# A feed-forward stage whose eight weights arrive while its first batch is computed, instead of ahead of it

### Which function is being tuned?

```python
B, T, D, INNER = 16, 256, 512, 2048          # float32 throughout
hidden = out + residual                      # (B, T, D), the stage's input x4
y = layer_norm(hidden, ln2_w, ln2_b)         # over D
y = gelu(y @ fc_w + fc_b, approximate=True)  # fc_w (512, 2048)
y = y @ proj_w + proj_b                      # proj_w (2048, 512)
return hidden + y
```

### What does the change do?

`mlp` no longer calls `load_weights`. The sync engine issues the loads of x for batches 0 and 1 first, and then the eight weights through two staging tiles, now in the order fc0, pj0, fc1, pj1, fc2, pj2, fc3, pj3. The waits for all eight weights are gone; in the first batch TensorE waits, ahead of every second unit, for the one weight that it is about to use. ScalarE and VectorE split weights 0 to 2 at the end of turn 0, behind the preparation of batch 0, weights 3 and 4 behind unit 1 of the first batch, 5 and 6 behind unit 3, and 7 behind unit 5. The low part is made by `tensor_tensor` instead of `scalar_tensor_tensor`, and the staging tiles stay allocated through the stage. The other stages and the later batches have the instructions that they had.

```diff
@@ mlp: tiles
-                ws = load_weights(ctx, "F", [(f"fc{i}", fc[:, i * D:(i + 1) * D]) for i in range(4)]
-                                  + [(f"pj{i}", pj[i * D:(i + 1) * D, :]) for i in range(4)], wlo)
+                wld, whi = sig.two("F_wld"), sig("F_whi")
+                stage = [ctx.enter_context(nc.sbuf_tensor(f"F_stage{i}", [P, KC, D], F32, side="right")) for i in range(2)]
+                wsrc = [src for i in range(4) for src in (fc[:, i * D:(i + 1) * D], pj[i * D:(i + 1) * D, :])]
+                ws = [pair(ctx, f"w_{n}{i}", [P, KC, D]) for i in range(4) for n in ("fc", "pj")]
+                SPLIT_AT = {1: (3, 4), 3: (5, 6), 5: (7,)}
@@ sp_program
-                    SP.wait_ge(*wlo(8))
-                    SP.wait_ge(*vec(4))
                     for b in range(B):
                         if b >= 2:
                             SP.wait_ge(*out(NT * (b - 1)))
                         SP.dma_start(x[b % 2][:, :, :], tokens(x_in, b)).then_inc(*ld_x[b % 2].inc())
+                        if b == 1:
+                            for i in range(8):
+                                if i >= 2:
+                                    SP.wait_ge(*wlo(i - 1))
+                                SP.dma_start(stage[i % 2][:, :, :], wsrc[i].rearrange("(c p) n -> p c n", p=P)).then_inc(*wld[i % 2].inc())
@@ pe_program
-                    PE.wait_ge(*wlo(8))
                     def up_part(b, n):
                         ...
+                        if b == 0 and n % 2 == 0:
+                            PE.wait_ge(*wlo(n + 1))
                         ...
-                            w, q = ws[m // 4], m % 4
+                            w, q = ws[m // 4 * 2], m % 4
                     def down_part(b, n):
                         ...
-                        w = ws[4 + n // 2]
+                        if b == 0 and n % 2 == 0:
+                            PE.wait_ge(*wlo(n + 2))
+                        w = ws[n // 2 * 2 + 1]
@@ act_program
-                    ACTE.wait_ge(*wlo(8))
                     ACTE.wait_ge(*vec(4))
+                    def split_weight(i):
+                        ACTE.wait_ge(*wld[i % 2](i // 2 + 1))
+                        ACTE.activation(ws[i][0][:, :, :], stage[i % 2][:, :, :], ACT.Copy).then_inc(*whi.inc())
                                 ACTE.activation(hp[n % NH][0][:, :, :], hf[n % 2][:, :, :], ACT.Copy).then_inc(*hi_h.inc())
+                            if b == 0:
+                                for i in SPLIT_AT.get(n, ()):
+                                    split_weight(i)
                             ...
                             ACTE.activation(aTp[f % 2][0][:, :, :], aT[:, :, :], ACT.Copy).then_inc(*hi_a.inc())
+                        if c == 0:
+                            for i in range(3):
+                                split_weight(i)
@@ dve_program
-                    DVE.wait_ge(*wlo(8))
+                    def split_weight(i):
+                        DVE.wait_ge(*whi(i + 1))
+                        DVE.tensor_tensor(ws[i][1][:, :, :], stage[i % 2][:, :, :], ws[i][0][:, :, :].bitcast(F32),
+                                          ALU.subtract).then_inc(*wlo.inc())
                                 DVE.tensor_tensor(hp[n % NH][1][:, :, :], hf[n % 2][:, :, :], hp[n % NH][0][:, :, :].bitcast(F32),
                                                   ALU.subtract).then_inc(*lo_h.inc())
+                            if b == 0:
+                                for i in SPLIT_AT.get(n, ()):
+                                    split_weight(i)
                             ...
                                 norm_apply(x[f % 2], xn, nst, f, rstd, nrm)
+                        if c == 0:
+                            for i in range(3):
+                                split_weight(i)
@@ pool_program
-                    POOL.wait_ge(*wlo(8))
                     POOL.wait_ge(*vec(4))
```

### Where does the old version spend its time?

One profiled execution on the slowest core, in us unless ns is written; L12 is line 12 of the kernel. 1 busy time (PEld: TensorE's weight loads), 2 busy tenths in 40 slices (PEclk: granted clock), 3 DMA queues, 4 the chain that ended last, 5 costly groups with the idle time before them and its releaser, 6 DMA issues. The chain is left out here.

```text
span 4784.4 us, 68948 instructions
## 1 busy us (share of the span) xinstructions
PE 4022.5 (84%) x24992; PEld 3265.9 (68%) x24992; DVE 2554.3 (53%) x5804; ACT 1772.0 (37%) x4451; POOL 2492.5 (52%) x2090
## 2 busy tenths in 40 slices
PE   5989986787589998989985688858988884999999
PEld 4777775776466666666663576747777763999998
DVE  4666764222267777787875444436666663122121
ACT  3666663222112222222222222226666663333332
POOL 2766763111168888888886344416676761111110
PEclk8999998888788999898986788879999996999999
DMA  4454442112244445454443211134444432000000
GB/s 120 112 125 120 116 121 84 54 57 66 74 108 122 135 117 135 124 131 119 139 111 114 72 53 49 45 98 107 111 112 114 118 94 95 27 19 27 18 27 18
DMA packets 312930, 431.54 MB, mean 90 GB/s; under 512 B 69808, under 2 KB 217776, under 8 KB 312592
## 3 DMA queue, kind: packets, MB, share of 16 engines
q1 hardware_dynamic: 305680, 401.96, 31.7%
q0 software_dynamic: 6912, 25.17, 1.3%
HBM read 267.64 MB, written 58.72 MB: 68 GB/s over the span
## 5 line engine op out<-in xcount | busy, mean ns | idle before, releaser
L1292 POOL TENSOR_TENSOR C_V<-C_S,C_rT 128x1024 f32<-128x1024 f32 x256 | 552.4, 2158 | 125.5 <-DVE C_S L1228 125.3
L657 POOL TENSOR_SCALAR E_s<-E_s,E_rsum 128x256 f32<-128x256 f32 x512 | 471.8, 938 | 225.1 <-DVE E_rsum L631 225.1
L657 POOL TENSOR_SCALAR A_s<-A_s,A_rsum 128x256 f32<-128x256 f32 x512 | 467.9, 931 | 232.0 <-DVE A_rsum L631 230.3
L1888 DVE TENSOR_TENSOR F_hp_lo<-F_h,F_hp_hi 128x512 fp32r<-128x512 f32 x128 | 88.6, 692 | 496.5 <-ACT F_hp_hi L1863 496.3
L1228 DVE TENSOR_TENSOR_SCAN C_S<-bank,C_K 128x512 f32<-128x512 f32 x256 | 310.9, 1214 | 47.7 <-POOL C_K L1302 38.4
L455 ACT ACTIVATE A_s<-A_s,A_smin 128x256 f32<-128x256 f32 x512 | 256.1, 501 | 208.6 <-DVE A_smin L545 198.4
L455 ACT ACTIVATE E_s<-E_s,E_smin 128x256 f32<-128x256 f32 x512 | 256.1, 501 | 206.4 <-DVE E_smin L545 197.1
L1217 DVE TENSOR_TENSOR C_V<-C_V,vbank 128x1024 f32<-128x1024 f32 x256 | 308.0, 1203 | 18.8 <-DMA C_V<-act_vT 18.6
L1302 POOL TENSOR_TENSOR C_K<-C_V 128x508 f32<-128x508 f32 x256 | 273.6, 1069 | 55.3 <-DVE C_V L1217 55.2
L954 PE MATMUL bank<-C_V,C_gather 128*32 128x256 f32 x2048 | 187.1, 430 | 87.7 <-DVE C_yT L1236 64.2
L545 DVE CUSTOM_DVE_ANT_0 E_s<-vbank,E_mb 128x256 f32<-128x256 f32 x512 | 194.4, 416 | 65.8 <-PE vbank L350 65.7
(11 more groups left out here) (390 smaller groups left out, 12620.4 us busy)
## 6 DMA issues: line engine op xcount, KB each, us to landing
C_V<-act_vT SPq DMA_DIRECT2D x256, 512.0 KB
A_Qs<-A_QKp_hi SPq DMA_DIRECT2D x128, 128.0 KB, 2.5
A_Ks<-A_QKp_hi SPq DMA_DIRECT2D x128, 128.0 KB, 2.5
E_Ks<-E_QKp_hi SPq DMA_DIRECT2D x128, 128.0 KB, 2.5
E_Qs<-E_QKp_hi SPq DMA_DIRECT2D x128, 128.0 KB, 2.5
A_raw<-in_ctx SPq DMA_DIRECT2D x16, 512.0 KB, 4.1
A_whole<-in_xT SPq DMA_DIRECT2D x16, 512.0 KB, 5.1
A_Qs<-A_QKp_lo SPq DMA_DIRECT2D x64, 128.0 KB, 2.5
```

What stands on the lines that cost most here:

```text
L657: POOL.tensor_scalar(sm[h % NS][:, t, :], sm[h % NS][:, t, :], rsum_t[:, t, h:h + 1], None, ALU.mult).then_inc(*normed.inc())
L1292: POOL.tensor_tensor(Vk[N % NV][:, :, :].rearrange("p j (t e) -> p j t e", e=2), Sx[N % NX][:, :, :, None].broadcast_to([P, JQ, TP, 2]), r ...
L1888: DVE.tensor_tensor(hp[n % NH][1][:, :, :], hf[n % 2][:, :, :], hp[n % NH][0][:, :, :].bitcast(F32), ALU.subtract).then_inc(*lo_h.inc())
```

### How fast was the old version?

| | |
|---|---|
| time, median of 3 (lowest to highest) | 4799.01 us (4795.38 to 4803.19) |
| the profiled execution: its time, its span | 4786.11 us, 4784.4 us |
| PE (TensorE matmul) busy | 4022.5 us, 84% |
| PEld (weight load) busy | 3265.9 us, 68% |
| DVE (VectorE) busy | 2554.3 us, 53% |
| ACT (ScalarE) busy | 1772.0 us, 37% |
| POOL (GpSimd) busy | 2492.5 us, 52% |
| mean granted TensorE clock, whole span | 0.905 |
| first DMA issue of the feed-forward, its first product | 3981.70 us, 4040.87 us |

### What was predicted before the run?

The weights' supply alone was taken to bound the feed-forward's head, and TensorE the later batches. The first batch would end near 4052.5 against 4088.8, 36 us gained: 4799 - 36 = 4763 us, 8 times in 10 within 4755 to 4771.

### Faster or slower?

The kernel now needs 0.72% less time.

| | before | after |
|---|---|---|
| time, median of 9 (lowest to highest) | 4795.38 us (4773.38 to 4804.41) | 4756.37 us (4747.62 to 4770.57) |
| ratio, with its 95% interval | | 0.9928 (0.9909 to 0.9946) |
| span of the profiled execution | 4784.4 us | 4754.0 us |
| the feed-forward, from its first DMA issue to the end of the span | 802.70 us | 766.71 us |

The kernel became 0.72% faster, some 34 us by the ratio; the two medians are 39.0 us apart.

A forecast was written before the change was run, and what follows sets the result against it.

The forecast's parts named there:

- x first: Head of the feed-forward: x of batch 0 lands at about 3990, its preparation takes 10.7 us as before, to about 4000.6.
- Weight 0 behind the preparation: Head: ScalarE splits weight 0 only behind its preparation part; ready near 4002.6, 38.3 us sooner than the old first product.
- The supply keeps ahead of the use, in this order: First batch: weights arrive every 4.45 us, quicker than TensorE's demand of 5.7 us a weight.
- The first batch: The feed-forward's first batch takes about 50 us against 48.0 and ends near 4052.5 against 4088.8.
- A stall of 3 us for weight 2: First batch: weight 2, loaded after weight 0's split, comes near 4012; TensorE needs it near 4009, stalling about 3 us once.
- the time of the first two units: First batch: weight 0 ready near 4002.6 and weight 2 needed near 4009, before TensorE's one stall.
- The other side: First batch: early waits hold the granted clock at 0.5, its 48 us become about 85, eating the gain, for 4800 us.

### Why was the prediction right?

**The main cause.** Times with a plus sign count from the feed-forward's first DMA issue; weights are numbered from 0. In the kernel before, the head of the feed-forward was a series: eight weights loaded and split (+2.56 to +44.87 us), then x loaded and prepared (to +59.17), then the first product. The change lets the first product depend on x and one weight, and the other seven are loaded and split under the first batch's products. The first product came at +21.17 us, 38.00 us sooner; the first batch took 2.06 us longer; the other fifteen batches, with the stage's end, took 695.53 us against 695.58. The stage went from 802.70 to 766.71 us, 35.99 less, where 36 had been forecast, and the kernel's time to 0.9928 of what it was (0.9909 to 0.9946). The forecast of the time itself was 4763 us and 4756.37 us was measured: 3.6 us of the difference is that the kernel before has its median at 4795.38 us over nine executions, where it was 4799.01 over three, and the other 3 us are within the spread of the executions.

**Both halves are needed, and neither carries it.** With x ahead of the weights but TensorE waiting for all eight, the stage gained 7.01 us. With one weight waited for at a time but x loaded last, it gained 3.01 us. Together they gain 35.99 us, 26 us more than the two added. Alone, each leaves TensorE behind the eight weights' supply, once by its own wait for the eighth, and once because x is loaded behind them and the preparation stands behind their splits on ScalarE and VectorE.

**x first: right.** The prediction put the landing of x 8.3 us into the stage and the first batch's preparation at its old 10.7 us. x landed at +8.40, and the last low part of the preparation ended at +18.88, 10.5 us behind it. From issue to landing x of batch 0 took 5.84 us here, and 3.58 us in the kernel before, where it came last. The 2.5 MB issued within 2.2 us behind it need not be the cause. In the kernel before the first weight stood in the same place and landed 6.92 us after its issue, where a later one took 5.03 us; and the first 3 us of these transfers moved data slowly in both kernels, as the same stretch of the stage shows (before, then after; the last column is GB/s).

```profile
3984.70:3987.70 3.00, 0.00 (x0) 0.00 (x0) 0.00 (x0) 0.00 (x0) 0.00 (x0) 0.50 0.80 172
3990.29:3993.29 3.00, 0.00 (x0) 0.00 (x0) 0.00 (x0) 0.00 (x0) 0.00 (x0) 0.50 1.00 153
```

With weight 0's rounding moved ahead, weight 0 was seen to land 4.1 us behind x (+12.27 against +8.14), the time of the 1.5 MB that stand between the two landings at about 380 GB/s, so x did not share the queue evenly with what was issued behind it. The page "DMA: Bandwidth & Descriptors" of the Trainium skill, section "Queues, rings and completion order", says that each DMA engine consumes a queue's descriptors in ring order; the order of these two landings agrees. No run here issued x with nothing behind it at this place.

**Weight 0 behind the preparation: right.** ScalarE and VectorE run their programs in order, and the change puts the first split behind both parts of the preparation. It was forecast ready 20.9 us into the stage and was ready at +21.03. That this is the program's order and not the transfer was shown by moving the one rounding forward: the first product came 1.60 us sooner and the 1.20 us stall for weight 2 went. The stage took 3.92 us less, of which the last 1.1 us is a shorter slow start of the clock.

**The supply keeps ahead of the use, in this order: right.** The forecast was 4.45 us a weight against 5.7 us of products for each. With the splits between the units, weights 3 to 7 became ready 5.1 us apart on average (from +30.63 for weight 2 to +56.34 for weight 7), and TensorE never waited again behind weight 2. The least margin was 2.1 us: weight 4 was ready at +40.09 and needed at +42.20. That holds only because the weights come in the order of use. With the four `fc` weights first, TensorE needed the fifth weight for its first down part, stood still for 8.0 us, and the stage took 9.70 us more, about 3 us of it for the slow clock behind that stall: without the new order more than a quarter of the gain is gone.

**The first batch: the sum right by luck, two terms mis-sized.** A stall of 3 us for weight 2 was forecast and about 50 us for the batch, where the old 48.0 and the stall would make 51. The batch took 50.01 us, but the stall was 1.2 us. Weight 2 came at +30.63, where +30.3 was forecast; it was TensorE that came later. The other 0.86 us is slow clock: PE was busy 48.81 us in it against 47.95 before, for the same products. The granted clock was 0.50 for about 5.3 us from the first product on, so the first two units took 8.3 us, where the prediction had let TensorE reach the wait for weight 2 after 6.4 us. At full clock they take 5.70 us, and in the kernel before they took 7.70 us; with that figure the stall would have been forecast at about 1.7 us. In the batches behind it PE needs 46.05 us, which leaves 50.01 = 46.05 + 1.20 of stall + 2.76 of slow clock. The step that failed is the time of the first two units, counted too near to full speed. The stall was forecast 1.8 us too long, the slow clock 0.86 us too short, and the 50 was 1 us less than its own terms; these three cancelled.

**The other side did not come.** The prediction's strongest way to no gain was a granted clock held at 0.5 through the whole first batch by the waits in it. The clock was 0.50 for 5.3 us at the start of the batch, and the one stall of 1.2 us left it at full: here is the changed kernel's view of windows from the first product on, before, in and behind that stall.

```profile
4008.46:4013.70 5.24, 5.24 (x24) 5.24 (x25) 2.06 (x1) 0.03 (x1) 0.00 (x0) 0.50 0.80 270
4013.70:4016.70 3.00, 3.00 (x26) 2.86 (x24) 1.08 (x1) 2.98 (x2) 0.00 (x0) 0.98 0.60 218
4016.70:4018.00 1.30, 0.10 (x2) 0.04 (x1) 1.21 (x1) 1.26 (x4) 0.00 (x0) 1.00 0.05 19
4018.00:4020.00 2.00, 2.00 (x17) 2.00 (x18) 1.57 (x3) 1.97 (x5) 0.00 (x0) 1.00 0.37 60
```

The stall of 8.0 us, with the weights in the old order, did lower it, and the slow clock behind it cost about 3.0 us.

**The time of the whole kernel is less exact than that of the stage.** The stages ahead of the feed-forward have the same instructions in all six profiled kernels, and took 3972.31 to 4000.61 us. That spread of 28 us is not much smaller than the gain, and is the likely reason why the ratio's interval spans some 18 us, while the rest of the stage behind its first batch repeats to 0.05 us. The cause of the spread was not looked into.

### What carries over to other kernels?

Where a stage begins with a load of all its weights, list what its first product really needs, and count the gain only if every one of these is moved: here either half alone was worth 3 to 7 us, and both 36. Stream the rest in the order of first use, and compare the supply per tile with the work per tile, in that order. An engine that runs its program in order is a queue too: look for work that is ready early and stands behind work that is ready late (one rounding moved here was worth 2.8 us), since what it delays includes the next load into its buffer. Measure such a change from the stage's own first instruction.

### What did the runs show of the hardware?

The granted clock did not fall in TensorE's stall of 1.2 us and fell from 1.00 to 0.50 in one of 8.0 us. How long the slow part lasts after the first product was not the same each time. After a wait of 7.0 us it was about 5.3 us in the changed kernel and 4.4 us with the weights in the old order, so the length of the wait does not settle it. It was 4.0 us after a wait of 4.8 us in the kernel before, and 3.0 us after one of 5.7 us where weight 0 was rounded first. The windows below are of the old order, of the kernel before, and two of the run with weight 0 rounded first.

```profile
4006.93:4011.30 4.37, 4.37 (x20) 4.37 (x21) 2.06 (x1) 0.00 (x0) 0.00 (x0) 0.50 0.77 250
4040.87:4044.90 4.03, 4.03 (x19) 4.03 (x20) 0.00 (x0) 0.00 (x0) 0.00 (x0) 0.51 0.00 0
4020.18:4023.20 3.02, 3.02 (x14) 3.02 (x15) 2.09 (x1) 0.95 (x1) 0.00 (x0) 0.50 0.47 182
4023.20:4026.00 2.80, 2.80 (x25) 2.80 (x25) 1.81 (x1) 2.77 (x4) 0.00 (x0) 0.99 0.82 274
```

PE's busy time for the products of the first batch was 47.67 to 48.81 us in the five kernels without a long stall in it. So the cost of the slow start moves by 1 us or so between kernels without any difference in the products. What sets it is open, and a difference of that size in one trace is not to be put down to the edit.
